# A two-layer graph network on one core: the merged windows' column copies in four parts, and the count store ahead of the wait for gathers

## The chip, the cores and the metric

The kernel runs on one core of a Trainium2 chip. The metric is device time in microseconds of one execution, as the median of three runs; a shorter time is better. The profile is that of one further execution, whose own time stands beside the median below.

## The reference, cut to what matters

There are 12,500 nodes with 64 features, and 400,000 edges sorted by their destination `dst`. Layer 0 is a Gaussian mixture convolution, with the mean over the incoming edges. Layer 1 is two mean-aggregating graph convolutions over the same edges.

```python
# layer 0
gauss = jnp.exp(jnp.sum(-0.5 * diff * diff / (EPS + sigma[None] ** 2), axis=-1))
xj = x[src] @ g
msg = jnp.einsum('eko,ek->eo', xj.reshape(E, K, OUT_DIM), gauss)
summed = jax.ops.segment_sum(msg, dst, num_segments=N_NODES)
...
x = layernorm(x + silu(summed / jnp.maximum(cnt, 1.0)[:, None] + x @ root_w + bias + x))
# layer 1: twice, with a relu between
nbr_sum = jax.ops.segment_sum(h[src], dst, num_segments=n_nodes)
h @ W_self + (nbr_sum / jnp.maximum(deg, 1.0)[:, None]) @ W_neigh + b
```

## The kernel before, in words

The program has three stretches. A short one loads and transposes the edge lists. A long one, which I call the gather stage, goes over 98 tiles of 4096 edges. The last one runs layer 0's dense part and then both convolutions of layer 1 as products with a dense matrix of edge counts. The change touches only the gather stage.

For each tile of edges the gather stage does two things. It sums layer 0's weighted rows into their destinations, and it builds a 128-row slab of the count matrix (`count`, 3136 KB in DRAM), which layer 1 reads later. Five instruction streams run side by side and meet in semaphores.

- **GpSimd (POOL)** gathers the source rows of a tile into `gath` (two slots) in four groups of eight indirect DMAs (L512). Before a group it waits until the compute has used the same group two tiles back (`a_wg`, `a_wgd`); after a group it waits until all eight have landed (`a_g`, L516) and only then begins the next.
- **ScalarE (ACT)** runs `windows`: a tile has 16 units in four windows of four units. At the head of a window it waits for the landing of the group that it is to scale (`a_g`, L590); the last window of a tile waits for the first group of the next tile. In each unit it evicts counts from PSUM into `stage` (L595), and in between it scales half of the gathered rows (`rows`, L558).
- **VectorE (DVE)** makes the one-hot operands of the 16 units, scales the other half of the rows (`prepare`, L1307), makes the one-hots of the sums (L1324), and at the head of the next tile finishes the slab before with `listed` (L1450) and reduces its bound (`bound_of`, L1415).
- **TensorE (PE)** multiplies: L795 for layer 0's sums, L814 and L820 for counts, L767 for the listed pairs.
- **SyncE (SP)** issues the other DMAs with `after(part, t, s)`: the gather indices of tile t+3 (`load_idx`, L354), the store of slab t (L404), and the columns and table of tile t+2 (`load_cols`, L360 and L361). All of these share SP's one queue.

Tiles 48 to 97 are "merged". For them DVE makes keys of the next tile in `merge_ahead` (L1355, L1357; it waits for that tile's table, L1350), ACT copies 32 pairs of key columns in `copied` (L573), and DVE merges them (`merge`, L1362 to L1372). In the kernel before, `merge_ahead` stands behind unit 9 and `merge` behind unit 14 of the tile before, and all 32 copies stand in ACT's unit 12.

Of the kernel before, what the change touches and what calls it, by code (L numbers as in the profile page):

```python
# [20 lines left out]
NT = 98  # L21
KB = 32
W = 4
JW = P // W
NU = JW // 2
RU = 4
U = 4
CB = KB // U
# [10 lines left out]
TM = 48  # L39
# [9 lines left out]
T_WIN, T_B0, T_CHUNK, T_TILES, T_XT = 0, 11, 12, 12 + U, 12 + U + U // 2  # L49
PO = 256  # L50
T_X = T_XT + 1
TW_ = T_X + 2 * JW + 2
# [6 lines left out]
def gnn_kernel(nc, x, src, dst, attr, g, mu, sigma, root_w, bias, w_self1, w_neigh1, b1,  # L59
# [18 lines left out]
    with ExitStack() as ctx:  # L78
        def sb(name, shape, dt=F32):
            return ctx.enter_context(nc.sbuf_tensor(name, shape, dt))  # L80

        def sem(name):
            return ctx.enter_context(nc.semaphore(name))
# [81 lines left out]
        tab = sb("tab", [1, 2 * TW_], I32)  # L165
# [44 lines left out]
        both, behind2, merged_i, parts_i, parts = sca, bmx, winw, wi, wf  # L210
# [23 lines left out]
        a_mrg = sem("a_mrg")  # L234
# [11 lines left out]
        s_tick = [sem(f"s_tick{k}") for k in range(5)]  # L246
# [3 lines left out]
        a_g = [[sem(f"a_g{s}{u}") for u in range(U)] for s in range(2)]  # L250
# [86 lines left out]
        def _(sp):  # L337
            sp.wait_ge(s_pad, 1)

            for flat, nat, name in ((src, src_nat, "src"), (dst, dst_nat, "dst")):  # L340
                sp.dma_start(nat[0:EVEN, :].bitcast(I32), flat[0:EVEN * GE].rearrange("(g e) -> g e", e=GE)).then_inc(s_load[name], 16)
                for q in range(EVEN, NT):
                    n = GE if q < FULL else REST
# [9 lines left out]
            def load_idx(t, s):  # L353
                sp.dma_start(idx[:, s, :], idx_d[:, bass.ds(t * KB, KB)]).then_inc(a_idx[s], 16)  # L354

            def load_cols(t, s):

                sp.wait_ge(a_col, t * 32 + 1)
                sp.sem_inc(s_tick[4], 1)
                sp.dma_start(cols[:, s], cols_d.rearrange("f p b -> p f b")[:, :, bass.ds(t * KB, KB)]).then_inc(a_col, 16)  # L360
                sp.dma_start(tab[0:1, s * TW_:(s + 1) * TW_], tab_d[bass.ds(t, 1), :]).then_inc(a_col, 16)  # L361
# [29 lines left out]
            def after(part, t, s, last=False, rows=True):  # L391

                base = PARTS[part][0]
                if rows:

                    for u in range(U):
                        sp.wait_ge(a_g[1 - s][u], (t + base + s) * (8 * CB) + 16 * CB)
                        sp.sem_inc(s_tick[4], 1)
                    load_idx(t + (base + 3), 1 - s)
                sp.wait_ge(a_evac, t * NU + (base * NU + NU + 2))  # L400
                sp.sem_inc(s_tick[4], 1)
                sp.wait_ge(a_bnd, t + (base + 1))
                sp.sem_inc(s_tick[4], 1)
                sp.dma_start(tile_of(count[part][0], t), stage[:, s, None, 0:NT, :]).then_inc(a_st[s], 16)  # L404
                if not last:

                    sp.wait_ge(a_list, t + (base + 1))
                    sp.sem_inc(s_tick[4], 1)
                    load_cols(t + (base + 2), s)

            def tile_of(c, t):
                return c.rearrange("t p h n -> p t h n")[:, bass.ds(t, 1)]
# [108 lines left out]
        def _(act):  # L521
# [4 lines left out]
            for q in range(EVEN, NT):  # L526
                n = GE if q < FULL else REST
# [34 lines left out]

            places = [act.alloc_register(f"place{k}") for k in range(T_B0)]

            def copied(t, s):
                act.wait_ge(a_mrg, t * 8 + (2 - 8 * TM))
                act.sem_inc(s_tick[2], 1)
                act.load(places, tab[0:1, s * TW_:s * TW_ + T_B0])
                for j in range(JW):
                    v = act.snap(places[T_WIN + j // 3], min_val=0, max_val=(1 << 24) - 1)  # L570
                    at = nc.s_assert_within(act.snap(v // PO ** (j % 3) % PO, min_val=0, max_val=AT2), 0, AT2,
                                            skip_runtime_bounds_check_because="the tables hold places of two columns")
                    ins = act.copy(both[:, :, j], gr[:, bass.ds(at, 2)])  # L573
                ins.then_inc(a_mrg, 1)

            def windows(i, s, last, merged=False):
                act.wait_ge(a_st[s], 16 * i + 1)
                act.sem_inc(s_tick[2], 1)
                for u in range(U):
                    ahead = u < U - 1 or not last  # L580
                    s2, u2 = (s, u + 1) if u < U - 1 else (1 - s, 0)
                    i2 = i if (u < U - 1 or s == 0) else i + 1
                    if ahead:

                        act.wait_ge(a_chunk, 2 * U * i + (U * s + u + 2))
                        act.sem_inc(s_tick[2], 1)
                        if u2 == 0:
                            act.wait_ge(a_col, 64 * i2 + (32 * s2 + 33))
                            act.sem_inc(s_tick[2], 1)
                        act.wait_ge(a_g[s2][u2], 16 * CB * (i2 + 1))  # L590
                        act.sem_inc(a_land, 1)
                    for jj in range(4):
                        j = 4 * u + jj
                        act.wait_ge(a_used, 2 * NU * i + (s * NU + j + RU + 1))
                        act.copy(stage[:, s, :, j * 2 * W:(j + 1) * 2 * W].rearrange("p h (w n) -> p w h n", w=2),  # L595
                                 pu[j % 3][:, :, 0:CW].rearrange("p w (h n) -> p w h n", n=W)).then_inc(a_evac, 1)
                        if ahead:
                            rows(s2, u2, jj)
                        if merged and j == NU - 4:
                            copied(i * 2 + (s + 1), 1 - s)  # L600

            act.wait_ge(a_ones, 1)
            act.wait_ge(a_col, 33)
# [4 lines left out]
            with act.Fori(0, TM // 2 - 1, 1) as i:  # L608
                for s in range(2):
                    windows(i, s, False)  # L610
            windows(TM // 2 - 1, 0, False)
            windows(TM // 2 - 1, 1, False, True)
            with act.Fori(0, (NT - TM) // 2 - 1, 1) as i:
                for s in range(2):
                    windows(i + TM // 2, s, False, True)
            windows(NT // 2 - 1, 0, False, True)
            windows(NT // 2 - 1, 1, True)


# [13 lines left out]
            for c in range(25):  # L633
                s, n = c % 2, min(4, NT - 4 * c)
# [3 lines left out]
                for h in range(2):  # L638
                    ins = act.copy(catT0[:, s, h, 0:n, :], pb[2 * s + h][:, 0:n * P].rearrange("p (t q) -> p t q", q=P))
# [354 lines left out]
        def _(dve):  # L994
# [87 lines left out]
            for c in range(2):  # L1082
                ins = V.tensor_scalar(inner[0:NT, c, :], inner[0:NT, c, :], top[0:NT, c:c + 1], None, ALU.max)
# [37 lines left out]
            for c in range(2):  # L1121
                V.tensor_copy(sca[0:NT, c, :], pb[6 + c][0:NT, 0:JW])
                ins = V.tensor_copy(hist[0:NT, c, :], pb[6 + c][0:NT, 0:JW])
# [17 lines left out]
            for c in range(2):  # L1141
                ins = V.tensor_scalar(upto[:, c, :], upto[:, c, :], pb[5][0:NT, c:c + 1], None, ALU.add)
            link(ins)

            first, pairs, flag, at, code, rest = [tb[0:NT, k, :] for k in range(6)]
# [145 lines left out]
            def slot_of(t):  # L1291
                return dve.snap(t % 2, min_val=0, max_val=1) if not isinstance(t, int) else t % 2

            def words_of(t, s):
                dve.wait_ge(a_col, t * 32 + 33)
                dve.sem_inc(s_tick[3], 1)
                dve.load(words, tab[0:1, bass.ds(s * TW_, T_X + 2)])  # L1297
# [77 lines left out]
            def merged_counts(t, last=False):  # L1375

                s = slot_of(t)
                dve.wait_ge(a_pair, t * NU)
                V.tensor_copy(parts[:], parts_i[:]).then_inc(a_hand, 1)
                words_of(t, s)  # L1380
                dve.wait_ge(a_hand, t + (1 - DT))
                for u in range(U):
                    for n in range(u * NU // U, (u + 1) * NU // U):

                        dve.wait_ge(a_used, t * NU + (n + 1))
                        r = 2 * n % (2 * RU)
                        for w in range(2):
                            j = 2 * n + w
                            V.tensor_scalar(lo_flat[:, r, w, :], iota_h[:], parts[:, 1, j:j + 1], None, ALU.is_equal)  # L1389
                            ins = V.tensor_scalar(comp[:, r, w, 0:GW], iperm[:], parts[:, 0, j:j + 1], None, ALU.is_equal)  # L1390
                        ins.then_inc(a_pair, 1)
                        if n == 1:

                            listed(t - 1, slot_of(t + 1) if not isinstance(t, int) else 1 - t % 2)
                            base_of(t)
                        if n % (NU // U) == 1:
                            prepare(t, s, u)
                        if n == NU // 2 + 1 and not last:

                            merge_ahead(t + 1)  # L1400
                        if n == NU - 2 and not last:

                            merge(t + 1)
                for k in range(2):
                    dve.reg_mov(xw[k], words[T_X + k])
                dve.reg_mov(xn, words[T_XT])
# [340 lines left out]
```

## Time and profile before

| what | value |
|---|---|
| median of three runs | 7992.47 us (7985.57 to 8002.84) |
| the profiled execution: time, span | 8047.77 us, 8045.9 us |
| mean granted TensorE clock in the profiled execution | 0.80 |
| busy: PE, DVE, POOL, ACT | 64%, 54%, 42%, 34% of the span |
| gather stage | from about 300 us to 6070 us of the span |

The span is the time from the first to the last instruction of the profiled execution. Busy shares are averages over stages with different limits, so the rows further down are taken by stretch. "issue" as the cause of an idle time means that the profile shows no other engine that ended it.

### The profile page before, as it was taken

What the parts mean: (1) busy time and instruction counts of PE and PEld (TensorE: products, weight loads), DVE (VectorE), ACT (ScalarE), POOL (GpSimd) and SP (SyncE); (2) the same over time, 40 slices, a digit from 0 to 9 for tenths busy, and PEclk for the clock granted to TensorE, in tenths of its full rate; (3) what the DMA queues carried; (4) which work ended last, traced back from release to release, by engine and by line L of the source; (5) the groups of instructions that cost most, each with busy time, mean ns of one, the idle gap of its engine ahead of it and who ended that gap; (6) DMA issues with size and microseconds to landing.
All of it is one profiled execution on the core that took longest, in us unless ns stands there. A gap on an engine that the chain in (4) does not pass through costs nothing.

```text
span 8045.9 us, 144868 instructions
## 1 busy us (share of the span) xinstructions
PE 5141.5 (64%) x35195; PEld 4042.1 (50%) x35196; DVE 4379.7 (54%) x15088; ACT 2772.2 (34%) x8317; POOL 3360.0 (42%) x3146
## 2 busy tenths in 40 slices
PE   1555555555555555555555555555554699999999
PEld 1223333333444444443334333443443699999999
DVE  5667778766777666655555555555553422222222
ACT  3112333334444444455555555555451100000000
POOL 5013444445666666666666666666650000000000
PEclk5557888877787787777777777777775699999999
DMA  2001111112222222222222222222221399999998
GB/s 68 28 23 56 55 65 65 64 64 68 85 85 85 85 70 86 85 79 75 85 85 76 78 85 85 73 80 85 85 84 42 134 381 382 381 368 385 385 384 346
DMA packets 258352, 1082.32 MB, mean 135 GB/s; under 512 B 140102, under 2 KB 144230, under 8 KB 194406
## 3 DMA queue, kind: packets, MB, share of 16 engines
q1 hardware_dynamic: 142806, 968.66, 31.2%
q0 software_dynamic: 100352, 102.96, 5.6%
q10 hardware_dynamic: 14902, 8.11, 0.5%
q14 instruction: 268, 2.20, 0.1%
q8 instruction: 24, 0.39, 0.0%
HBM read 751.67 MB, written 327.81 MB: 134 GB/s over the span
## 4 chain that ended last, share of the span: by engine, by line
PE 34%; issue 19%; DVE 18%; DVEq 12%; POOL 7%; DMA 4%; ACT 3%; another core or an unknown queue 1%; SPq 1%; ACTq 0%; POOLq 0%
PE pw L965 20%; POOL rE L512 7%; PE pw L795 6%; DVE rE L1264 5%; PE pw L820 3%; DVEq L1297 3%; DVEq L1467 3%; DMA rE<-in_x,idx 2%; DVE rE L1262 2%; DVE rE L1324 2%; PE pw L767 2%; DVE rE L1390 1%; DMA tab<-tab_d 1%; DVE rE L1389 1%; DVEq L1264 1%
## 5 line engine op out<-in xcount | busy, mean ns | idle before, releaser
L512 POOL DMA_INDIRECT rE<-in_x,idx x3136 | 3357.8, 1071 | 2680.9 <-issue 2495.7
L795 PE MATMUL pw<-rE 128*128 128x193 f32 x7824 | 1774.0, 391 | 946.3 <-DVE rE L1324 813.8
L595 ACT CAST rB<-pw 128x792 bf16<-128x792 f32 x1568 | 1252.7, 813 | 3247.8 <-PE pw L820 1081.7
L795 PEld LDWEIGHTS pw<-rE 128*128 128x128 f32 x7824 | 1620.9, 232 | 1163.7 <-DVE rE L1324 983.0
L558 ACT ACTIVATE rE<-rE,cols 128x64 f32<-128x64 f32 x4704 | 1255.0, 344 | 9.3 <-DMA tab<-tab_d 8.2
L820 PE MATMUL pw<-rE 128*128 128x396 f16 x3840 | 822.3, 362 | 669.8 <-DVE rE L1264 471.2
L1264 DVE TENSOR_SCALAR rE<-iperm,gr 128x392 f16<-128x392 f16 x3840 | 1062.3, 317 | 9.7 <-issue 8.8
L820 PEld LDWEIGHTS pw<-rE 128*128 128x128 f16 x3840 | 370.4, 104 | 1060.1 <-DVE rE L1264 547.1
L814 PE MATMUL pw<-rE 128*128 128x396 f16 x1600 | 449.0, 396 | 648.2 <-DVE rE L1390 483.9
L965 PE MATMUL pw<-rB,rA 128*128 128x192 bf16 x9604 | 810.8, 246 | 0.1
L965 PE MATMUL pw<-rE,rA 128*128 128x192 bf16 x9604 | 810.4, 246 | 0.1
L965 PEld LDWEIGHTS pw<-rB,rA 128*128 128x128 bf16 x9604 | 790.6, 98 | 1.8 <-issue 0.2
L965 PEld LDWEIGHTS pw<-rE,rA 128*128 128x128 bf16 x9604 | 790.5, 98 | 1.6
L1262 DVE TENSOR_TENSOR rE<-iota,lr 128x256 f16<-128x256 f16 x1920 | 547.5, 285 | 113.0 <-PE pw L820 38.9
L1324 DVE TENSOR_TENSOR rE<-iota,local 128x1024 f32<-128x1024 f32 x489 | 594.2, 1215 | 0.0
L814 PEld LDWEIGHTS pw<-rE 128*128 128x128 f16 x1600 | 128.1, 103 | 903.5 <-DVE rE L1390 628.4
L664 ACT COPY gcol<-pw 128x128 f32<-128x128 f32 x196 | 52.0, 265 | 1492.3 <-PE pw L973 1491.3
L1390 DVE TENSOR_SCALAR rE<-iperm,wf 128x392 f16<-128x392 f16 x1600 | 533.8, 334 | 0.0
L1389 DVE TENSOR_SCALAR rE<-iota_h,wf 128x128 f16<-128x128 f16 x1600 | 398.9, 249 | 185.4 <-issue 176.0
L767 PE MATMUL pw<-rE 128*128 x822 | 315.9, 490 | 242.9 <-DVE rE L1257 111.4
L1307 DVE TENSOR_TENSOR rE<-rE,cols 128x768 f32 (+1 forms) x392 | 373.3, 952 | 85.7 <-issue 66.4
L1244 DVE TENSOR_TENSOR rA<-pw,rA 128x193 f32 x491 | 174.5, 355 | 424.9 <-PE pw L795 325.8
(256 smaller groups left out, 2669.2 us busy)
## 6 DMA issues: line engine op xcount, KB each, us to landing
rA<-count SPq DMA_DIRECT2D x392, 1568.0 KB, 8.4
count<-rB SPq DMA_DIRECT2D x98, 3136.0 KB
rE<-in_x,idx POOLq DMA_INDIRECT x3136
cols<-cols_d SPq DMA_DIRECT2D x98, 64.0 KB
cols_d<-rA SPq DMA_DIRECT2D x3, 1568.0 KB, 5.2
rA<-in_edge_attr ACTq DMA_DIRECT2D x1, 4608.0 KB
out<-gcol ACTq DMA_DIRECT2D x97, 32.0 KB, 6.0
count<-rB SPq DMA_DIRECT2D x8, 224.0 KB, 2.0
```

The costliest lines, as they stand in the source:

```text
L512: pool.indirect_dma_start(out=gath[:, s, u * CB + b, :], out_offset=None, in_=x, in_offset=bass.IndirectOffsetOnAxis(ap=idx[:, s, u * CB + ...
L558: ins = act.activation(wgath[:, u % 2, b, k * D:(k + 1) * D], gath[:, s, bb, :], ACT.Copy, scale=cols[:, s, 1 + k, bb:bb + 1])
L595: act.copy(stage[:, s, :, j * 2 * W:(j + 1) * 2 * W].rearrange("p h (w n) -> p w h n", w=2), pu[j % 3][:, :, 0:CW].rearrange("p w (h n) -> ...
L795: ins = pe.matmul(sums[side][:, 0:AW], onehot[:, side, bb, :], wgath[:, side, bb, :], start=(bb == 0), stop=(bb == CB - 1))
L814: ins = pe.matmul(pu[n % 3][:, w, 0:CW], lo_flat[:, r, w, :], comp[:, r, w, :], start=True, stop=True)
L820: ins = pe.matmul(pu[n % 3][:, w, 0:CW], lo1h[:, r, :, b], comp[:, r, b, :], start=(p == b == 0), stop=(p == pairs_w - 1 and b == 1))
L965: ins = pe.matmul(pb[s][:, 0:TW], ring[:, s, hi, :], table[:, hi].rearrange("p c d -> p (c d)"), start=False, stop=False, skip_group_check ...
L1262: V.tensor_tensor(lo1h[:, r], iota_2[:], lr[:, None, bass.ds(even, 2)].broadcast_to([P, P, 2]), ALU.is_equal)
L1264: ins = V.tensor_scalar(comp[:, r, h, 0:GW], iperm[:], float(GW * j), gr[:, bass.ds(at + h, 1)], ALU.add, ALU.is_equal)
L1324: V.tensor_tensor(onehot[:, side], iota[:, None, :].broadcast_to([P, CB, P]), local[:, :, None].broadcast_to([P, CB, P]), ALU.is_equal).th ...
L1389: V.tensor_scalar(lo_flat[:, r, w, :], iota_h[:], parts[:, 1, j:j + 1], None, ALU.is_equal)
L1390: ins = V.tensor_scalar(comp[:, r, w, 0:GW], iperm[:], parts[:, 0, j:j + 1], None, ALU.is_equal)
```

## The change

Two edits, in two streams, and one that belongs to the second.

- SP: in `after` the wait for the gathers of tile t+1 and the load of tile t+3's indices move from the head to the end. The store of slab t and the loads of tile t+2's columns and table now stand ahead of them.
- ACT: in the merged tiles the 32 copies are spread over units 6 to 9, eight in each. The wait and the register load of the table's words stay with the first part, the semaphore step with the last. The one tile that prepares the first merged tile keeps all 32 copies in unit 12.
- DVE: `merge_ahead` moves from behind unit 9 to behind unit 4.

```diff
@@ sync: after(part, t, s, last, rows)
-                if rows:
-                    for u in range(U):
-                        sp.wait_ge(a_g[1 - s][u], (t + base + s) * (8 * CB) + 16 * CB)
-                        sp.sem_inc(s_tick[4], 1)
-                    load_idx(t + (base + 3), 1 - s)
                 sp.wait_ge(a_evac, t * NU + (base * NU + NU + 2))
...
                     load_cols(t + (base + 2), s)
+                if rows:
+                    for u in range(U):
+                        sp.wait_ge(a_g[1 - s][u], (t + base + s) * (8 * CB) + 16 * CB)
+                        sp.sem_inc(s_tick[4], 1)
+                    load_idx(t + (base + 3), 1 - s)
@@ scalar: copied, windows
-            def copied(t, s):
-                act.wait_ge(a_mrg, t * 8 + (2 - 8 * TM))
-                act.sem_inc(s_tick[2], 1)
-                act.load(places, tab[0:1, s * TW_:s * TW_ + T_B0])
-                for j in range(JW):
+            def copied(t, s, part=None):
+                if not part:
+                    act.wait_ge(a_mrg, t * 8 + (2 - 8 * TM))
+                    act.sem_inc(s_tick[2], 1)
+                    act.load(places, tab[0:1, s * TW_:s * TW_ + T_B0])
+                for j in range(JW) if part is None else range(8 * part, 8 * part + 8):
...
-                ins.then_inc(a_mrg, 1)
+                if part is None or part == 3:
+                    ins.then_inc(a_mrg, 1)
...
-                        if merged and j == NU - 4:
+                        if merged == "first" and j == NU - 4:
                             copied(i * 2 + (s + 1), 1 - s)
+                        if merged == "parts" and 6 <= j < 10:
+                            copied(i * 2 + (s + 1), 1 - s, j - 6)
@@ vector: merged_counts
-                        if n == NU // 2 + 1 and not last:
+                        if n == 4 and not last:
                             merge_ahead(t + 1)
```

## Rows read from the trace of the kernel before

**Rows 1.** Merged stretch: busy us of PE, PEld, DVE, ACT, POOL; clock, DMA share, GB/s.
```profile
3350.00:6042.00 2692.00, 1475.18 (x6163) 1062.88 (x6162) 1474.75 (x4996) 1412.08 (x4800) 1689.50 (x1600) 0.76 0.25 82
```
**Rows 2.** POOL by line, 3350 to 6042 us: busy, mean ns | idle before, what ended it.
```profile
L512 POOL DMA_INDIRECT rE<-in_x,idx x1600 | 1689.5, 1056 | 1005.1 <-issue 898.9 <-ACT rE L558 85.9 <-DVE rE L1307 20.2
```
**Rows 3.** POOL's waits, 3350 to 6042 us: waited in total, times, longest.
```profile
POOL rE L512 <- ACT rE L558: 85.9, 30, 3.2
```
**Rows 4.** DVE by line, 3350 to 6042 us.
```profile
L1324 DVE TENSOR_TENSOR rE<-iota,local 128x1024 f32<-128x1024 f32 x274 | 333.0, 1215 | 0.0
L1307 DVE TENSOR_TENSOR rE<-rE,cols 128x768 f32 x200 | 190.1, 950 | 44.5 <-issue 32.4 <-DVE wbase L1410 12.0
L1244 DVE TENSOR_TENSOR rA<-pw,rA 128x193 f32 x274 | 97.2, 355 | 331.1 <-PE pw L795 255.7 <-issue 74.9
...
L1355 DVE TENSOR_SCALAR gr<-gcol,tile_g 128x40 f32 x50 | 12.5, 250 | 330.2 <-DMA tab<-tab_d 205.9 <-issue 123.7 <-DVE rE L1264 0.6
```
**Rows 5.** Timeline of SP and POOL around one merged tile's store.
```profile
5010.23 0.34 SPq L354 DMA_DIRECT2D idx<-idx_d  x1
5011.01 0.36 SPq L404 DMA_DIRECT2D count<-rB  x1
5011.34 1.37 POOL L512 DMA_INDIRECT rE<-in_x,idx  x1 [2.76 <-issue]
...
5024.55 1.04 POOL L512 DMA_INDIRECT rE<-in_x,idx  x1 [2.80 <-issue]
```
**Rows 6.** Timeline of DVE in the same merged tile.
```profile
5022.47 0.24 DVE L1355 TENSOR_SCALAR gr<-gcol,tile_g 128x40 f32 x1 [9.04 <-DMA tab<-tab_d]
...
5034.32 0.22 DVE L1362 TENSOR_TENSOR sca<-sca,bmn 128x64 f32<-128x64 f32 x1 [4.91 <-ACT sca L573]
...
5047.04 0.29 DVE L1415 TENSOR_REDUCE bound<-rB  x1 [0.30 <-DVE rB L1450]
```
**Rows 7.** Timeline of ACT, POOL and DVE where ACT waits for a landing.
```profile
3308.80 0.82 ACT L595 CAST rB<-pw 128x792 bf16<-128x792 f32 x1 [8.00 <-DMA rE<-in_x,idx]
3310.04 0.94 POOL L512 DMA_INDIRECT rE<-in_x,idx  x1 [3.40 <-issue]
3313.81 0.81 ACT L595 CAST rB<-pw 128x792 bf16<-128x792 f32 x1
...
3323.33 0.29 DVE L1415 TENSOR_REDUCE bound<-rB  x1 [0.30 <-DVE rB L1450]
```
**Rows 8.** Timeline of POOL and SP: two stores issued inside a group.
```profile
2475.99 1.00 POOL L512 DMA_INDIRECT rE<-in_x,idx  x1 [3.10 <-issue]
2483.77 0.69 SPq L404 DMA_DIRECT2D count<-rB  x1
2494.70 1.25 POOL L512 DMA_INDIRECT rE<-in_x,idx  x1 [8.50 <-issue]
...
6017.64 50.84 SPq L404 DMA_DIRECT2D count<-rB  x2
6030.95 0.96 POOL L512 DMA_INDIRECT rE<-in_x,idx  x1 [9.56 <-issue]
```
**Rows 9.** Timeline of POOL and SP: a store issued late in a group.
```profile
2271.55 0.94 POOL L512 DMA_INDIRECT rE<-in_x,idx  x1 [3.37 <-ACT rE L558]
2282.50 0.01 SPq L404 DMA_DIRECT2D count<-rB  x1
2284.22 0.94 POOL L512 DMA_INDIRECT rE<-in_x,idx  x1 [2.74 <-DVE rE L1307]
```
**Rows 10.** SP's own waits, 2090 to 3350 us: waited in total, times, longest.
```profile
SPq L398 <- DMA rE<-in_x,idx: 886.0, 71, 15.0
```
**Rows 11.** Timeline of SP and POOL at the start of POOL's 26th tile.
```profile
2086.83 0.61 SPq L404 DMA_DIRECT2D count<-rB  x1
2089.99 0.45 SPq L354 DMA_DIRECT2D idx<-idx_d  x1
2090.02 1.29 POOL L512 DMA_INDIRECT rE<-in_x,idx  x1 [4.18 <-issue]
```

More of the change, by code:

```diff
@@ L573, in copied, with windows @@
                     ins = act.copy(both[:, :, j], gr[:, bass.ds(at, 2)])
-                ins.then_inc(a_mrg, 1)
-            def windows(i, s, last, merged=False):
+                if part is None or part == 3:
+                    ins.then_inc(a_mrg, 1)
+            def windows(i, s, last, merged=None):
                 act.wait_ge(a_st[s], 16 * i + 1)
@@ L611, in _ @@
             windows(TM // 2 - 1, 0, False)
-            windows(TM // 2 - 1, 1, False, True)
+            windows(TM // 2 - 1, 1, False, "first")
             with act.Fori(0, (NT - TM) // 2 - 1, 1) as i:
                 for s in range(2):
-                    windows(i + TM // 2, s, False, True)
-            windows(NT // 2 - 1, 0, False, True)
+                    windows(i + TM // 2, s, False, "parts")
+            windows(NT // 2 - 1, 0, False, "parts")
             windows(NT // 2 - 1, 1, True)
```

## The prediction

> **What bounds the kernel now.** I read the page first, and its engine shares mislead: no engine is busy two thirds of the span. So I cut the gather stage by stretch. In the merged stretch, tiles 48 to 97, PE, DVE and ACT are busy 52 to 55% and POOL 63% [rows 1]; by busy time none of them is full.
>
> The answer is in POOL's idle time. Its 1600 gathers take 1056 ns each, and 1005.1 us of idle time stand before them, nearly all put down to "issue" [rows 2]. The timeline shows two gaps: 0.30 us between gathers of a group, and about 2.8 us between one group's last gather and the next group's first [rows 5], which is where L516 waits for the landing. One group is thus 8 x 1.056 + 7 x 0.30 = 10.55 us, plus the landing wait (1005.1 - 1400 x 0.30) / 200 = 2.93 us, together 13.5 us. Four groups are 53.9 us a tile, 50 tiles 2695 us, and the stretch is 2692 us. POOL's serial loop is the whole stretch. The waits that name ACT (85.9 us) or DVE (20.2 us) [rows 2] are no others: 85.9 us are 30 waits, 2.86 us each and none over 3.2 [rows 3], the same landing wait under another name.
>
> Against this DVE has slack: 1474.75 us busy and 331.1 us on PE before L1244 [rows 1, 4] are 36 us a tile of 53.9. Its visible stalls, 330.2 us ahead of `merge_ahead` [rows 4] and in one tile 9.04 us for the table and 4.91 us for the copies [rows 6], lie under POOL's loop. ACT even idles 8.00 us for a landing when nothing of the merge is in its way [rows 7].
>
> **The change part by part.** *Copies in four parts, keys early.* The 32 copies and the register load stay, so ACT gets no less work; DVE loses the 4.91 us wait and part of the 9.04 us. At unit 4 the keys need the table sooner, and it still follows the 3136 KB store in SP's queue: DVE was released 11.5 us after that store's issue (5011.01 to 5022.47) [rows 5, 6]. DVE will wait there again, some 4 us, now ahead of units 5 onward. All this is off POOL's loop: 0 us by itself. If the cover were gone, the waits would be worth at most 14 us a tile. What is late next is the landing, as in [rows 7].
>
> *The store ahead of the gather wait.* This is the part that touches the bound. Before, SP sees the groups of tile t+1 landed and then issues indices, store, columns: the store at 5011.01, POOL's next group at 5011.34 [rows 5]. So the store's data pass while POOL is issuing and are through before that group's landing wait, which is 2.80 us as ever. After the change the store goes as soon as the slab is bounded, wherever in POOL's group that falls. What stands behind the moved gather wait on SP is the next tile's wait for evictions, which comes later than those gathers anyway.
>
> What a store inside a group costs can be read. Issued 7.8 us after a group's first gather (2475.99 to 2483.77), it makes the landing wait 8.50 us, 5.7 more than 2.8; another case gives 9.56, 6.8 more [rows 8]. Issued 10.9 us after it (2271.55 to 2282.50) it costs nothing, 2.74 us [rows 9]; at about 0 nothing either [rows 5]. The next group began 10.9 and 13.3 us after the store's issue, and without a store it begins some 13.4 us after the group's own start, so a store issued t us into the group costs about t + 10.9 - 13.4 or more, that is, nothing below 2, some 5 at 8, and nothing again near 11.
>
> Where will it fall? From above: in a tile where ACT waits for the landing, the bound ends at 3323.62, 13.6 us after the group's start at 3310.04, with a slower per-unit DVE form than the merged tiles have [rows 7]. From below: the last eviction after that landing ends 4.6 us after the group's start (3314.62), and add and reduce need about another 1.2 us: 5.8 us. Between them: in a merged tile the bound ended at 5047.33, 22.8 us after 5024.55 [rows 5, 6]; without its two stalls of 9.04 and 4.91 us it is 8.8. I take 6 to 9, near the last, and a price of 5.5 us.
>
> Not in every tile: 274 one-hots stand against 200 groups [rows 4], so 37% of the groups have a second round, which makes DVE wait for PE and moves the bound by some 5 us, past 11, where the price is zero. Per tile that is 0.63 x 5.5 = 3.5 us; over 48 tiles (the last two stores already go without the gather wait) 166 us. Bounds: 0 a tile, and 6.8 a tile or 326 us.
>
> *Tiles 25 to 47.* SP waited for gathers 71 times there, in groups of four about 17 tiles [rows 10]. Those stores move too. In the last five or so the bound falls at about 13.6 [rows 7], free; the other 12 fall anywhere, on average (11 - 2) x 3 / 13.5 = 2 us, so 24 us; bounds 0 and 82.
>
> *The indices behind the store.* Moved past the store, columns and table of SP's queue, `load_idx` of tile t+3 no longer goes a tile early. In the first tiles the compute is the bound and POOL leads, so a late start is made up. The last pause that I find in POOL's timeline beyond a landing ends with the start of its 26th tile (32 gathers to a tile), at 2090.02, 3.2 us after a store's issue [rows 11]. The indices would be issued at about 2090 and land behind the store, at 2086.83 + 11.5 = 2098.3: POOL starts 8 us later and, bound from there on, keeps it. Bounds 0 and 12. Later tiles load indices some 50 us ahead of need, as before.
>
> The order of completion bears on this. On an SDMA engine the queues take turns packet by packet (the Trainium skill, "DMA: Bandwidth & Descriptors", "Queues, rings and completion order"). By that rule a gather would lose one packet's turn rather than the rest of the store; with an estimate of half the measured price the sum below would be some 105 us. The trace disagrees so far: 8.50 and 9.56 us are nearly the store's whole length. That rule is part of the first rival.
>
> Sum: 166 + 24 + 8 = 198 us; bounds 0 and 420. Against the profiled execution that is 8045.9 + 198 = 8244 us of span; its time of 8047.77 lies 55 us above the median, so I add the sum to the median: 7992.5 + 198 = 8190 us.
>
> **The rivals.** *The store misses the landing.* POOL stays the bound, but the slab is bounded later than 10 us into the group, or the gathers get their turns. For it: [rows 9], and the 13.6 of [rows 7]. Against it: the 8.8. Only the late indices and a few collisions are left, 8 to 30 us: about 8010 us.
>
> *Every tile pays.* The delayed landing shifts the compute with it, the phase locks, and the second rounds don't move it out. For it: the two prices of [rows 8] lie above 5.5. 48 x 6.5 + 24 + 8 = 344: about 8335 us.
>
> *POOL does wait for the compute.* This ends on the other side. If the waits that name ACT and DVE are the release of `gath` and not the landing, earlier compute removes them: at most 85.9 + 20.2 = 106 us, about 7890 us. It decides if these waits would end before the landing; against it, they are as long as a plain landing, 2.8 us [rows 3, 5]. The edit would then do what its words say. That it doesn't, with DVE's waits gone and the time unmoved, is the first rival.
>
> **How the numbers follow.** The forecast has 0.62, the missed landing 0.20, every tile 0.10, the waits for compute 0.08. The predicted time is the forecast's. Its own range is 8080 to 8270. The range to hold 8 in 10 reaches from the missed landing's 7995 to 8300. About 0.2% (16 us) is what a measurement of this kernel can tell from no change. Faster by more: 0.06. Within: 0.14, most of it the missed landing's lower half. Slower: 0.80.
>
> **What would show it.** DVE's wait before L1355 shrinks and the one before L1362 nearly vanishes, whatever the time does. ACT's evictions wait for landings in every merged tile. SP's store stands 6 to 9 us after a group's first gather in most merged tiles, and that group's landing wait reads 7 to 9 us while the others stay at 2.8; POOL's idle before L512 in the merged stretch rises from 1005 to about 1170 us with the busy time near 1690. POOL starts its 26th tile about 8 us later. I am wrong if the landing waits stay at 2.8, if the stores stand past 10 us, if POOL's 1056 ns per gather moves, or if the tiles get shorter than 53.9 us.

## The result

| | median, us | lowest to highest, us | ratio to before |
|---|---|---|---|
| before, four executions | 7993.40 | 7985.57 to 8002.84 | |
| after, four executions | 8094.54 | 8085.45 to 8099.62 | 1.0125 [1.0107, 1.0142] |

The change makes the kernel 101 us slower. 8190 was predicted, with a range of 7995 to 8300: sign and mechanism came as forecast, the size is about half.

### The profile page after: what moved, and what is told of

It reads as the page before. It is cut to its first block, busy times and chain, and to the rows that moved or that the text cites. A ratio compares the mean times of both kernels' runs of the same rounds, so it can differ in the third digit from the quotient of the medians.

```text
span 8090.0 us, 144868 instructions
## 1 busy us (share of the span) xinstructions
PE 5199.0 (64%) x35195; PEld 4117.9 (51%) x35196; DVE 4384.6 (54%) x15088; ACT 2698.4 (33%) x8317; POOL 3309.8 (41%) x3146
## 4 chain that ended last, share of the span: by engine, by line
PE 31%; POOL 19%; issue 16%; DVE 13%; DMA 10%; DVEq 8%; ACT 3%; SPq 0%; ACTq 0%; POOLq 0%
PE pw L969 20%; POOL rE L512 19%; DMA rE<-in_x,idx 8%; DVE rE L1268 4%; PE pw L799 4%; PE pw L824 3%; DVEq L1471 2%; DVE rE L1266 2%; PE pw L771 2%; DVEq L1301 2%; PE pw L936 1%; DMA tab<-tab_d 1%; ACT rB L597 1%; ACT rE L558 1%; DVEq L1253 1%
## 5 line engine op out<-in xcount | busy, mean ns | idle before, releaser
L512 POOL DMA_INDIRECT rE<-in_x,idx x3136 | 3307.6, 1055 | 2774.3 <-issue 2511.2
L799 PE MATMUL pw<-rE 128*128 128x193 f32 x7824 | 1846.1, 402 | 860.8 <-DVE rE L1328 812.6
L597 ACT CAST rB<-pw 128x792 bf16<-128x792 f32 x1568 | 1268.4, 812 | 3377.0 <-DMA rE<-in_x,idx 1557.9
L799 PEld LDWEIGHTS pw<-rE 128*128 128x128 f32 x7824 | 1695.7, 241 | 1087.6 <-DVE rE L1328 980.2
L1328 DVE TENSOR_TENSOR rE<-iota,local 128x1024 f32<-128x1024 f32 x489 | 593.5, 1214 | 0.0
L1394 DVE TENSOR_SCALAR rE<-iperm,wf 128x392 f16<-128x392 f16 x1600 | 537.3, 336 | 0.0
```

What stands on the lines that cost most here:

```text
L512: pool.indirect_dma_start(out=gath[:, s, u * CB + b, :], out_offset=None, in_=x, in_offset=bass.IndirectOffsetOnAxis(ap=idx[:, s, u * CB + ...
L799: ins = pe.matmul(sums[side][:, 0:AW], onehot[:, side, bb, :], wgath[:, side, bb, :], start=(bb == 0), stop=(bb == CB - 1))
L1328: V.tensor_tensor(onehot[:, side], iota[:, None, :].broadcast_to([P, CB, P]), local[:, :, None].broadcast_to([P, CB, P]), ALU.is_equal).th ...
```

## The profile after

Lines have moved by up to four: L1324 of before is L1328, L1355 is L1359, L1362 is L1366, L595 is L597; the gathers stay at L512. Busy time by engine in the merged stretch of after (PE, PEld, DVE, ACT, POOL, then clock, DMA share, GB/s):

```profile
3350.00:6042.00 2692.00, 1478.53 (x5902) 1108.72 (x5903) 1432.95 (x4771) 1289.82 (x4630) 1566.78 (x1540) 0.75 0.25 78
```

No engine became full. In the same 2692 us there are 1540 gathers where there were 1600 [rows 1]: fewer tiles pass. POOL by line in after:

```profile
L512 POOL DMA_INDIRECT rE<-in_x,idx x1540 | 1568.6, 1019 | 1125.5 <-issue 1050.0 <-DVE rE L1311 62.7 <-ACT rE L558 12.8
```

Two numbers moved, in opposite directions. Idle time per tile is 1125.5 / 1540 x 32 = 23.39 us, against 1005.1 / 1600 x 32 = 20.10 us [rows 2]: 3.29 us a tile more waiting. And a gather takes 1019 ns where it took 1056: 32 x 37 ns = 1.18 us a tile less work. Together 2.1 us a tile more.

The timeline of after around one store shows the waiting:

```profile
5363.02 0.95 POOL L512 DMA_INDIRECT rE<-in_x,idx  x1 [2.74 <-issue]
...
5371.25 0.29 DVE L1419 TENSOR_REDUCE bound<-rB  x1 [0.30 <-DVE rB L1454]
5371.79 0.37 SPq L398 DMA_DIRECT2D count<-rB  x1
...
5373.32 0.97 SPq L361 DMA_DIRECT2D tab<-tab_d  x1
...
5380.11 0.82 ACT L597 CAST rB<-pw 128x792 bf16<-128x792 f32 x1 [12.45 <-DMA rE<-in_x,idx]
...
5381.28 1.19 POOL L512 DMA_INDIRECT rE<-in_x,idx  x1 [8.41 <-issue]
...
5384.15 0.23 DVE L1359 TENSOR_SCALAR gr<-gcol,tile_g 128x40 f32 x1
```

The store goes out 8.8 us after its group's first gather, as soon as the slab is bounded. That group's landing, 2.74 us for the group before it, now takes 8.41 us. ACT stands still for it as well, and the keys (L1359), whose table was loaded early, wait for nothing. SP's own waits and ACT's longest in after, merged stretch:

```profile
SPq L408 <- DMA rE<-in_x,idx: 1352.7, 124, 14.9
SPq L395 <- ACT rB L597: 908.4, 48, 22.8
SPq L397 <- DVE bound L1419: 220.2, 48, 8.1
```

```profile
ACT rB L597 <- DMA rE<-in_x,idx: 1129.4, 180, 12.5
```

In all 48 tiles of this stretch SP waits for the evictions (L395) and for the bound (L397) and then stores at once. ACT waits for landings 180 times in 48 tiles of four groups: the compute has caught up with the gathers and stands behind them. DVE by line in after:

```profile
L1328 DVE TENSOR_TENSOR rE<-iota,local 128x1024 f32<-128x1024 f32 x263 | 319.4, 1215 | 0.0
...
L1359 DVE TENSOR_SCALAR gr<-gcol,tile_g 128x40 f32 x48 | 11.7, 244 | 150.7 <-DMA tab<-tab_d 150.7
L1366 DVE TENSOR_TENSOR sca<-sca,bmn 128x64 f32<-128x64 f32 x48 | 11.0, 229 | 23.1 <-ACT sca L574 23.1
```

One-hots stand at 263 for 192 groups, so second rounds come in 37% of them, as before. DVE's wait for the table fell from 330.2 us [rows 4] to 150.7, its wait for the copies to 23.1. The edits did what they say. The time went the other way, since none of this was on POOL's loop, and the store's new place was.

## The experiments

The theory: POOL's serial loop sets the pace, and a store issued inside a group holds that group's landing up. The rivals: the merge edits do the harm; or the store would do the same wherever it stands. What stayed open after the first runs was why a gather got shorter, and what the edits would do in a kernel whose POOL does not stop for each landing. Each ratio is to executions of the kernel before taken beside that run; their medians lie between 7977 and 7999 us, so medians of different runs compare only to some 20 us.

**SP's order alone.** The kernel before with only the move in `after`:

```diff
-                if rows:
-                    for u in range(U): ... load_idx(t + (base + 3), 1 - s)
                 sp.wait_ge(a_evac, ...)
 ...
                     load_cols(t + (base + 2), s)
+                if rows:
+                    for u in range(U): ... load_idx(t + (base + 3), 1 - s)
```

> Theory (a store that passes during POOL's landing wait holds up that wait): the slab is bounded later than in the changed kernel, since all 32 copies again stand in ACT's unit 12, but the table comes early. Before, the bound ended 18 to 25 us after the start of the second group of the next tile; without the wait for the table of some 7 us it ends 11 to 18 us after, which is between the end of that group's issue and 4 us into the next group. Few landing waits are hit, each lightly: about 1 us a tile, 8000 to 8060 us. Rival (the order on SP's queue costs by itself, through the late indices): the same +100 us as the whole change. Rival (the edits on ACT and DVE make it slow): as before, 7990 us.

Measured: 8127.67 us (8117.27 to 8130.03), ratio 1.0182 [1.0166, 1.0197]. This is more than the whole change, and far above the 8000 to 8060 that the theory's own expectation gave it; the rival of the late indices, with its +100 us, came nearer. POOL by line, and a stretch of its timeline with SP's (only gathers that begin a group):

```profile
L512 POOL DMA_INDIRECT rE<-in_x,idx x1515 | 1580.1, 1043 | 1113.2 <-issue 1005.2 <-ACT rE L558 76.3 <-DVE rE L1307 31.8
```

```profile
5010.20 0.94 POOL L512 DMA_INDIRECT rE<-in_x,idx  x1 [2.79 <-issue]
5013.22 0.36 SPq L398 DMA_DIRECT2D count<-rB  x1
...
5025.59 0.94 POOL L512 DMA_INDIRECT rE<-in_x,idx  x1 [4.14 <-issue]
...
5064.65 0.94 POOL L512 DMA_INDIRECT rE<-in_x,idx  x1 [2.74 <-issue]
...
5072.11 0.37 SPq L398 DMA_DIRECT2D count<-rB  x1
...
5082.81 1.12 POOL L512 DMA_INDIRECT rE<-in_x,idx  x1 [8.38 <-issue]
...
5098.16 0.94 POOL L512 DMA_INDIRECT rE<-in_x,idx  x1 [3.18 <-issue]
```

The stores take turns here: one stands 3.0 us into a group and makes its landing 4.14 us, the next 7.5 us into it, 8.38 us. In the trace 25 of the 50 merged tiles have their store at 2.8 to 3.1 us, with landing waits of 4.0 to 4.9, and 24 at 7.3 to 7.8, with 8.3 to 9.1; none is free. The theory's expectation had only the first of these places, and took most stores to be free. That the late indices are not the cause is shown by the small store further down, which has the same order on SP and is faster than the kernel before. Idle time is 1113.2 / 1515 x 32 = 23.51 us a tile, as after the whole change (23.39). The merge edits are not needed for the harm.

**The merge edits alone.** The kernel after with SP's old order (the diff above reversed).

> Theory: the stores keep their place at a group's start, every landing wait stays at 2.8 us; the keys at unit 4 now wait for a table that is loaded late, DVE stalls there for 20 us or more a tile but catches up under POOL's loop: within 30 us of the kernel before. Rival (the edits on ACT and DVE make it slow): 8090 us.

Measured: 8002.07 us (7997.93 to 8011.70), ratio 1.0030 [1.0019, 1.0041]. POOL and DVE by line:

```profile
L512 POOL DMA_INDIRECT rE<-in_x,idx x1560 | 1654.0, 1060 | 986.4 <-issue 903.3 <-DVE rE L1311 44.1 <-ACT rE L558 39.0
```

```profile
L1359 DVE TENSOR_SCALAR gr<-gcol,tile_g 128x40 f32 x48 | 11.7, 244 | 395.4 <-DMA tab<-tab_d 395.4
L1366 DVE TENSOR_TENSOR sca<-sca,bmn 128x64 f32<-128x64 f32 x49 | 11.0, 225 | 18.7 <-ACT sca L574 18.7
```

POOL's loop is unmoved: 986.4 / 1560 x 32 = 20.23 us idle a tile, 1060 ns a gather. The copies' wait goes (18.7 us), the wait for the table grows (395.4 us in 48 tiles, before 330.2 in 50 [rows 4]), since the keys came forward and the table did not. That is 8.2 us a tile and not the 20 or more that were expected. All of it stays under the loop, apart from some 25 us (0.3%).

**The store held to a free place.** The kernel after, with SP waiting for the first two groups of tile t+1 ahead of the store and for the other two behind it:

```diff
+                if rows:
+                    for u in range(2):
+                        sp.wait_ge(a_g[1 - s][u], ...)
                 sp.wait_ge(a_evac, ...)
 ...
-                    for u in range(U):
+                    for u in range(2, U):
```

> The changed kernel, with the store held until the first two groups of the next tile have landed, so that its data pass at the start of the third group. Theory: all landing waits back at about 2.8 us in the merged tiles (third group too), 165 us of the changed kernel's waits gone, and if the shorter gathers of the changed kernel (1019 instead of 1056 ns) stay, 7900 to 7950 us; if they go back, 7970 to 8000 us. Rival (the indices or the edits on ACT and DVE are what costs): 8090 us.

Measured: 7955.75 us (7949.91 to 7964.17), ratio 0.9972 [0.9962, 0.9983]: below both kernels, and between the two ranges expected, as the gather's 1037 ns lie between 1019 and 1056. POOL by line, and one tile of the timeline:

```profile
L516 POOL DMA_INDIRECT rE<-in_x,idx x1555 | 1612.4, 1037 | 982.3 <-issue 868.2 <-DVE rE L1315 81.4 <-ACT rE L562 32.7
```

```profile
4929.20 0.94 POOL L516 DMA_INDIRECT rE<-in_x,idx  x1 [2.75 <-issue]
4941.01 0.37 SPq L402 DMA_DIRECT2D count<-rB  x1
4941.82 0.94 POOL L516 DMA_INDIRECT rE<-in_x,idx  x1 [2.79 <-issue]
...
4954.72 0.94 POOL L516 DMA_INDIRECT rE<-in_x,idx  x1 [2.85 <-issue]
```

The store now goes 11.8 us into the group, when its gathers have landed. The same 3136 KB cost POOL nothing there: 2.79 and 2.85 us. Three us of phase are worth 139 us by the medians and 122 by the ratios, which is against the rival by which the store's place does not matter.

**A store of a fourteenth.** The kernel after, whose later tiles store 224 KB of the slab's 3136. Layer 1 then reads the slabs of the first tiles in place of theirs, so this kernel leaves out the counts of the later tiles:

```diff
-  sp.dma_start(tile_of(count[part][0], t), stage[:, s, None, 0:NT, :])
+  nh = NT if part == 0 else NT // 14
+  sp.dma_start(tile_of(count[part][0], t)[:, :, 0:nh, :], stage[:, s, None, 0:nh, :])
```

> The changed kernel, where tiles 26 to 97 store a fourteenth of their slab (224 KB instead of 3136 KB) and layer 1 reads the slabs of the first part in place of theirs, so that its traffic stays the same; the output is not the reference's. Theory: landing waits at 2.8 us in all merged tiles, about 190 us less than the changed kernel, 7880 to 7930 us. Rival (the store's data don't matter): 8090 us.

Measured: 7888.73 us (7884.44 to 7890.56), ratio 0.9887 [0.9872, 0.9903]. Timeline:

```profile
4479.76 1.11 POOL L513 DMA_INDIRECT rE<-in_x,idx  x1 [2.76 <-issue]
...
4488.51 0.37 SPq L399 DMA_DIRECT2D count<-rB  x1
...
4492.49 0.94 POOL L513 DMA_INDIRECT rE<-in_x,idx  x1 [2.89 <-issue]
```

At the same 8.8 us into the group the small store costs 0.1 us where the full one costs 5 to 6. It is the store's bytes that hold the landing, not its issue. Its gathers keep the short time of after (next fence), so that comes from elsewhere.

```profile
L513 POOL DMA_INDIRECT rE<-in_x,idx x1549 | 1569.1, 1013 | 966.4 <-issue 889.1 <-DVE rE L1312 77.3
```

**The same small store in the kernel before**, to see what the store's data cost there (the same diff, which leaves out the same counts).

> The kernel before with the small store of 224 KB in tiles 26 to 97, layer 1 reading the first part's slabs; the output is not the reference's. Asked is why a gather took 1019 ns in the changed kernel and 1056 before. If a store's data beside a gather's issue lengthen the gather: 1056 falls to 1030 or less (0.8 us a tile), 40 to 60 us less than before, about 7930 us. If only the place of DVE's work sets it: 1050 to 1060 ns, 7965 to 7985 us.

Measured: 7960.06 us (7957.21 to 7965.96), ratio 0.9953 [0.9936, 0.9970].

```profile
L513 POOL DMA_INDIRECT rE<-in_x,idx x1555 | 1629.8, 1048 | 979.3 <-issue 930.9 <-ACT rE L559 38.5 <-DVE rE L1308 10.0
```

1048 ns against 1056, and 979.3 / 1555 x 32 = 20.15 us idle a tile against 20.10. So in the kernel before, the store lay almost free, and its data do not explain the 37 ns. Both numbers lie just outside what the second theory gave (1050 to 1060 ns, 7965 to 7985 us) and farther from the first. The 39 us between the medians are more than 8 ns a gather make in the merged tiles (13 us); the rest is not placed.

**What makes a gather longer.** In the timeline of before, beside [rows 5]:

```profile
5025.90 2.01 POOL L512 DMA_INDIRECT rE<-in_x,idx  x1 [0.30 <-issue]
...
5026.13 0.96 DVE L1307 TENSOR_TENSOR rE<-rE,cols 128x768 f32 x1
...
5027.40 1.23 DVE L1324 TENSOR_TENSOR rE<-iota,local 128x1024 f32<-128x1024 f32 x1
5028.21 1.32 POOL L512 DMA_INDIRECT rE<-in_x,idx  x1 [0.30 <-issue]
...
5029.83 0.94 POOL L512 DMA_INDIRECT rE<-in_x,idx  x1 [0.30 <-issue]
```

Gathers beside one of DVE's two large products take 2.01 and 1.32 us, the next one 0.94. To test it, the kernel before with both products shortened in the merged tiles. DVE then scales one row block of four and makes two of eight one-hots, and the rest of both operands is stale:

```diff
-                n, side = CB - RB, u % 2
+                n, side = 1 if short else CB - RB, u % 2
+                m = 2 if short else CB
...
-                    V.tensor_tensor(onehot[:, side], iota[:, None, :].broadcast_to([P, CB, P]),
+                    V.tensor_tensor(onehot[:, side, 0:m], iota[:, None, :].broadcast_to([P, m, P]),
```

> The kernel before, but in the merged tiles DVE scales one row block of four (192 elements a partition in place of 768) and makes two of eight one-hots (256 in place of 1024); the rest of both operands is stale, so that the output is not the reference's. Theory A (a gather is longer while one of DVE's two large products runs): in the trace of before the merged tiles' gathers take 943 ns while DVE is idle, 1463 ns where the scaling product covers most of one and 1166 ns where the one-hot product does, and lie under these for 73 and 121 ns each on average; with both products a quarter as long the mean falls from 1056 to 960 to 990 ns, POOL's loop by 2 to 3 us a tile, and the time to 7840 to 7900. Theory B (a gather's length goes by its place in the group or the tile and not by DVE): 1045 to 1060 ns, and 7980 to 8000, as POOL's loop sets the pace and DVE's shorter work is off it.

Measured: 7874.02 us (7867.21 to 7883.01), ratio 0.9861 [0.9845, 0.9878], inside the first theory's range.

```profile
L512 POOL DMA_INDIRECT rE<-in_x,idx x1556 | 1518.8, 976 | 994.3 <-issue 862.4 <-ACT rE L558 83.6 <-DVE rE L1308 48.3
```

```profile
L1325 DVE TENSOR_TENSOR rE<-iota,local 128x256 f32<-128x256 f32 x269 | 111.0, 413 | 0.0
L1308 DVE TENSOR_TENSOR rE<-rE,cols 128x192 f32 (+1 forms) x196 | 68.4, 349 | 40.6 <-DVE wbase L1411 32.0 <-ACTq L591 8.3 <-issue 0.3
```

The products shrink to 413 and 349 ns, and the gather from 1056 to 976 ns. 80 ns x 32 x 50 tiles are 128 us, less 0.35 us a tile more idle time 110 us; 117 us were measured. DVE, "slack" by its busy share, reaches into POOL's loop by this way.

**POOL's landing waits taken off the loop.** If the landing wait is the price, a kernel that doesn't stop for it should be free of it. Here POOL waits for a group's landing one group later, and for the last group of a tile at its end:

```diff
-                        pool.wait_ge(a_g[s][u], 16 * CB * (i + 1))
+                        if u:
+                            pool.wait_ge(a_g[s][u - 1], 16 * CB * (i + 1))
+                        if u == U - 1:
+                            pool.wait_ge(a_g[s][u], 16 * CB * (i + 1))
```

It was put on the kernel before, on the one after, and on the one with the held store.

> The kernel before, where POOL waits for a group's landing one group later (the last group of a tile still for its own). Theory (POOL's loop of issue and landing wait is the bound of the tiles from the 26th on): a tile's loop falls from 53.8 to about 46 us; the compute, with some 48 us a tile of its own, then takes over, so 3 to 6 us a tile over 73 tiles: 7550 to 7780 us. Rival (the compute is the bound and POOL only seems full): as before, 7980 us.

> The changed kernel with the same edit on POOL. Theory: a store that holds up one group's landing no longer stops POOL, which has another group in flight, and the compute is the bound now, so that the earlier copies, keys and columns pay: faster than the kernel before with that edit, by 1 to 5 us a tile, 7350 to 7700 us; at the least not slower than it. Rival (the order on SP's queue costs by itself): some 100 us slower than the kernel before with that edit.

> The changed kernel with the store held until two groups have landed, and the same edit on POOL. Theory: with the landing waits hidden there is nothing left to save by holding the store: within 30 us of the changed kernel with the edit on POOL, and slower where the held store makes the columns late. Rival: about 140 us faster than it, the difference that holding made without the edit on POOL.

| kernel | median, us (lowest to highest) | ratio to before |
|---|---|---|
| later waits on before | 7481.67 (7479.30 to 7482.60) | 0.9353 [0.9338, 0.9369] |
| later waits on after | 7640.16 (7633.73 to 7641.19) | 0.9550 [0.9534, 0.9566] |
| later waits on the held store | 7640.05 (7636.62 to 7641.47) | 0.9551 [0.9535, 0.9567] |

Against the same kernels without it these gain some 520, 450 and 320 us, and before with it is below the 7550 to 7780 expected. But after with it is 158 us slower than before with it, which I had not expected: with no landing on the loop the store's place should not matter. The held store agrees that it is not the place. Three more kernels tell the parts apart: before with later waits and SP's new order alone; before with later waits and the merge edits alone; and these edits with the keys behind unit 7 and the copies in units 9 to 12 instead of 4 and 6 to 9:

```diff
-                        if merged == "parts" and 6 <= j < 10:
-                            copied(i * 2 + (s + 1), 1 - s, j - 6)
+                        if merged == "parts" and 9 <= j < 13:
+                            copied(i * 2 + (s + 1), 1 - s, j - 9)
...
-                        if n == 4 and not last:
+                        if n == 7 and not last:
```

> The kernel before with POOL's landing waits one group later, and of the change SP's order alone. The kernel with the whole change and the later waits took 7640, that of before with them 7482. Theory A (keys at unit 4 make DVE wait for the table, which costs once the compute sets the pace): the order alone costs next to nothing here, 7470 to 7520, with a merged period near 46.2 us. Theory B (the indices behind the store start POOL late in every tile, and POOL leads no more): 7620 to 7660, a merged period of 48.6 us, and POOL idle for 5 to 13 us at the head of tiles.

> The kernel before with POOL's landing waits one group later, and of the change the early keys and the copies in four parts, with SP's old order. Theory A: 7600 to 7700, a merged period of 48 to 50 us, with DVE's key instruction waiting 2 to 6 us for the table in about half of the tiles. Theory B: 7470 to 7520, a merged period near 46.2 us.

> As the run with the later landing waits and early keys, but with the keys behind unit 7 and the four parts of the copies in ACT's units 9 to 12. In before with later waits DVE waits 2.5 us a merged tile for ACT's copies (124.4 us in 50 or so tiles) and never for the table at unit 9. Theory A: the table is there by unit 7 or nearly, and the wait for the copies goes: 7380 to 7490. Theory B says nothing of the keys: the same, 7470 to 7490.

| kernel | median, us (lowest to highest) | ratio to before |
|---|---|---|
| later waits, SP's new order | 7480.47 (7474.07 to 7484.39) | 0.9354 [0.9338, 0.9369] |
| later waits, merge edits | 7639.41 (7637.09 to 7640.75) | 0.9552 [0.9536, 0.9568] |
| later waits, merge edits with later keys | 7466.43 (7466.01 to 7469.81) | 0.9338 [0.9322, 0.9353] |

All three lie as the first theory has them (the last one 4 us below the second's range): the order costs nothing there, the merge edits with the keys at unit 4 the whole 158 us. POOL and DVE by line, 3350 to 5400 us, first of before with later waits, then of the merge edits with later waits:

```profile
L512 POOL DMA_INDIRECT rE<-in_x,idx x1429 | 1491.5, 1044 | 559.7 <-issue 524.8 <-DMA rE<-in_x,idx 21.9 <-DVE rE L1311 6.6
L1366 DVE TENSOR_TENSOR sca<-sca,bmn 128x64 f32<-128x64 f32 x44 | 9.7, 221 | 124.4 <-ACT sca L577 124.4
```

```profile
L512 POOL DMA_INDIRECT rE<-in_x,idx x1354 | 1432.6, 1058 | 619.0 <-issue 569.1 <-DMA rE<-in_x,idx 22.9 <-ACT rE L562 17.4
```

```profile
L1363 DVE TENSOR_SCALAR gr<-gcol,tile_g 128x40 f32 x42 | 10.6, 252 | 134.5 <-DMA tab<-tab_d 134.3
L1370 DVE TENSOR_TENSOR sca<-sca,bmn 128x64 f32<-128x64 f32 x43 | 9.1, 212 | 12.9 <-ACT sca L578 12.9
```

With later waits POOL idles 559.7 / 1429 x 32 = 12.53 us a tile, 7.6 less than before. Of this 31 x 0.30 + 2.75 = 12.05 us are its own gaps and the one landing at the end of a tile, so POOL still sets the pace there. With the merge edits it idles 14.63 us: it now waits for the compute. DVE waits 134.5 us at the keys, in 42 tiles 3.2 us each. With the keys at unit 7 the same view reads

```profile
L1363 DVE TENSOR_SCALAR gr<-gcol,tile_g 128x40 f32 x45 | 10.6, 236 | 44.2 <-DMA tab<-tab_d 43.0 <-issue 1.2
L1370 DVE TENSOR_TENSOR sca<-sca,bmn 128x64 f32<-128x64 f32 x45 | 9.8, 218 | 82.6 <-ACT sca L578 82.6
```

that is, 1.0 and 1.8 us a tile, and the time is back. Shown is that the place of keys and copies together makes the 158 us. No run moves one without the other, and DVE's wait for the copies fell (124.4 to 12.9 us) by nearly as much as the wait for the table rose, so that the table alone is the cause is argued: its wait stands at unit 4, ahead of most of a tile's work, the other one behind unit 14. This is the quickest kernel of the study, 6.6% below before. It lies 15 us under the one with later waits alone, and their intervals overlap.

## Why the prediction was right, and where its size was not

The sum by its terms. The second column is read in the profile of after, as the text below works out:

| term | predicted, us | measured, us |
|---|---|---|
| collisions in the merged tiles | 166 | 164 |
| tiles 25 to 47 | 24 | 13 |
| late indices | 8 | about 0 |
| a gather's own time | 0 | -59 |
| sum | 198 | 118 |

*What bounds the kernel.* Shown. The landing waits moved, and the time moved with them, in after, SP's order alone, the held store and the small store, while DVE's and ACT's waits changed by hundreds of us without it.

*The store inside a group.* The place, read from [rows 5, 6, 7], and the price, read from [rows 8], both came. In the trace of after, 30 of the 50 merged tiles have their store 8.3 to 8.8 us into a group (60%; 63% predicted; "6 to 9, near the last"). The landing wait there is 7.6 to 8.5 us, 7.90 on average, so the price is 5.1 us (5.5 predicted). Fourteen stand at 9.8 us or later and cost nothing, three at 0.4 to 0.6, which cost nothing, and three at 2.6 to 3.4, which cost 1.8 to 6. From POOL's line: 3.29 us x 50 = 164 us. The second rounds go with it as predicted: all 30 stores at 8.3 to 8.8 us follow a first window with one one-hot, and 18 of the other 20 one with two. But a store is free already from 9.8 us and not only from 11.

The trace tells why, since its semaphore updates give each gather's own landing. Of the group at 5363.02, seven gathers land 1.5 us after their issue ends, as always; only the eighth, whose issue ends 1.1 us after the store's, takes 7.1 us. Over the merged tiles of after, a gather whose issue ends before the store's issue or 9.5 us and more behind it lands in 1.4 to 1.6 us; in between it takes up to 7.7, and beside the small store at most 1.9. A store past the last gather's issue, at some 9.7 us, finds nothing left to hold up.

The Trainium skill ("DMA: Bandwidth & Descriptors", "Queues, rings and completion order") lets queues take turns packet by packet, and gives a packet as some 9 to 17 descriptors. The prediction made of this an estimate of half the price, and some 105 us. The half does not follow from it: in the profile a full store is 128 records of 25,088 bytes, which is eight for each of the 16 DMA engines, so that, if a record is a descriptor, one turn can be an engine's whole share. The runs show a landing of 8.41 us behind 3136 KB, and of 2.89 behind 224 KB at the same place. A gather that lost the turn of one record would be 1 us late (a record takes 0.97 us); the eighth one above is 5.6 us late. How much of the store one turn takes no run here shows.

*The rivals.* The landing was not missed, and not every tile pays: 17 of 50 pay nothing. POOL does not wait for the compute: its waits that name DVE and ACT, 62.7 and 12.8 us in the line of after, are still there with the compute early, now mostly under DVE's name; they are 24 waits, none over 3.4 us.

*Copies and keys at nothing.* Right for this kernel, with some 25 us against it in the run of the merge edits alone. The prediction named what they would cost if the cover were gone, at most 14 us a tile; with the landing waits off the loop the two edits cost 158 us, 3.2 us for each of 50 tiles. DVE waits for the table at unit 4 as the prediction has it ("DVE will wait there again, some 4 us"): 3.1 us a tile in after.

*The step that failed* is one that the prediction put as a check and not as a term: "if POOL's 1056 ns per gather moves". It took the gathers' time for a constant, and it is not. In the traces, gathers with DVE idle beside them take 943 ns before and 946 after. Those mostly under a large product are 237 of 1176 before, at 1281 ns on average, and 185 of 1128 after, at 1125 ns (each gather of 3350 to 5317 us counted with the instruction of DVE that covers most of it). Their excess over 943 is 68 ns a gather before, 30 ns after: the difference is the whole 37 ns. That the products lengthen gathers is shown by the run that shortened them. Gathers mostly under DVE's one-tensor products (L1390, in after L1394) take 1076 ns before and 1061 after; they too are longer than 943, but hardly moved. How the change moved the two apart stays open. It is not the held landing, since with the small store there is none and a gather takes 1013 ns; and SP's order alone has 1043 ns, the merge edits alone 1060, so most of it needs both.

*Tiles 25 to 47* cost 13 us and not 24: what landing waits have above 2.75 us sums to 20.1 us there before and 32.8 after. *Late indices* cost nothing. The timeline of after, and of the merge edits alone with SP's old order, where POOL's 26th tile begins:

```profile
2004.89 0.37 SPq L398 DMA_DIRECT2D count<-rB  x1
...
2007.93 0.50 SPq L354 DMA_DIRECT2D idx<-idx_d  x1
2008.39 1.06 POOL L512 DMA_INDIRECT rE<-in_x,idx  x1 [0.31 <-issue]
2017.01 1.06 POOL L512 DMA_INDIRECT rE<-in_x,idx  x1 [7.55 <-ACT rE L558]
```

```profile
2006.64 0.37 SPq L404 DMA_DIRECT2D count<-rB  x1
...
2016.27 0.34 SPq L354 DMA_DIRECT2D idx<-idx_d  x1
2017.35 1.54 POOL L512 DMA_INDIRECT rE<-in_x,idx  x1 [7.96 <-issue]
```

2017.01 against 2017.35: the store holds up a landing that POOL waits for in either order, and the indices land beside it. By the semaphores in after, POOL's wait for that landing ends at 2015.40 and the one for the indices at 2015.77. The prediction had added their delay to a wait that covers it.

The sum of the measured terms is 118 us, and the medians differ by 101. The 17 us between are not placed: the profiled execution of before lies 55 us above its median, and its tiles 2 to 24 took 77.95 us each, against 73.9 to 74.7 in the traces of after and of all the other runs, so the two spans can't be subtracted there. For the same reason the 2090.02 of [rows 11] is some 70 us late; in the other traces POOL's 26th tile begins at 2010 to 2021.

## What to carry to other kernels

Where a loop stops for each group's landing, first ask whether it has to: one wait moved a group later was worth 6.5%, more than any order of the other queue. Until then the place of a large store within the group decides: look for the stretch after a landing, where the engine issues and nothing has to land for some 10 us. And before making operands earlier, see what they wait for themselves: once POOL's loop was shorter, keys and copies three units later were worth 173 us, since the keys' table had not come any sooner.

## What the hardware showed that I had not expected

- A gather's issue on POOL takes 0.94 us alone and up to 2.01 us beside one of DVE's products of two tensors. The Trainium skill ("SBUF — State Buffer", "SBUF: two separate sides") states that such a DVE operation and a GpSimd operation that reads SBUF exclude each other from a shared pair of ports for a whole instruction. The traces agree in kind: 1056 ns falls to 976 when the products have a quarter of the elements. No run here shows that the ports are the cause.
- A store of 3136 KB from another queue holds up the gathers that are issued in the 9.5 us behind it: such a gather lands up to 7.7 us after its issue in after, and up to 9.1 in SP's order alone, in place of 1.5, and the next group begins 9.5 us (5371.79 to 5381.28) or 10.7 us (5072.11 to 5082.81) after the store's issue. One of 224 KB does not. Issued when the group has landed, the large one costs nothing (2.85 us), though the next group's first gathers are late: in the trace of the held store the first two take 6.0 to 7.6 us, the later ones less, and the eighth, issued 10.2 to 11.7 us behind the store, 1.4 to 1.6. Why a gather waits for most of the store is open.
